# Eight wide expert chunks run between the drain slots of the graph layer, from counts of 9 of the 16 pairs

**Profiler page.** The page is one execution under the profiler, slowest core; times in us unless marked ns, Lnnn a source line. Parts: engine busy times, 40 slices in busy tenths (PEclk is TensorE's granted clock), DMA queues, the critical chain, the costliest instruction groups (busy, mean ns, idle before and its releaser), DMA issues.

```text
span 532.8 us, 16373 instructions
## 1 busy us (share of the span) xinstructions
PE 472.9 (89%) x4119; PEld 463.3 (87%) x4119; DVE 377.9 (71%) x1881; ACT 386.1 (72%) x1006; POOL 304.1 (57%) x332
## 2 busy tenths in 40 slices
PE   1799999899989999402999999999999999999993
PEld 1789999899989998301999999999999999999993
DVE  3599999779879997733566767767676766777661
ACT  2588888768878887101778787887878787878781
POOL 0372766765766777662365656565655656565654
PEclk9999999979999999555899999999999999999998
DMA  8678445424443431112122222222222221222200
GB/s 241 166 234 257 128 132 160 128 84 149 131 126 120 128 122 47 41 46 79 49 75 66 73 64 79 65 76 66 78 69 77 72 77 58 73 59 67 74 26 27
DMA packets 66664, 51.82 MB, mean 97 GB/s; under 512 B 10348, under 2 KB 62326, under 8 KB 66624
## 3 DMA queue, kind: packets, MB, share of 16 engines
q1 hardware_dynamic: 56560, 34.12, 22.6%
q0 software_dynamic: 9056, 17.07, 9.5%
q10 hardware_dynamic: 1008, 0.21, 0.2%
HBM read 30.53 MB, written 22.59 MB: 100 GB/s over the span
## 4 chain that ended last, share of the span: by engine, by line
PE 69%; issue 9%; POOL 9%; DVE 7%; DMA 2%; ACT 1%; POOLq 1%; ACTq 1%; DVEq 0%; SPq 0%
PE bank L1192 26%; PE bank L1180 17%; POOL rows_by_group L468 8%; PE bank L1175 5%; PE bank L1162 3%; PE bank L1061 3%; PE bank L1074 3%; PE bank L1079 3%; PE bank L1098 2%; PE bank L1089 2%; PE bank L1048 2%; PE bank L1039 1%; DMA bgb<-in_L_ffn_bg 1%; DVE st L694 1%; DVE row L687 1%
## 5 line engine op out<-in xcount | busy, mean ns | idle before, releaser
L483 POOL DMA_INDIRECT out_rows<-ob,out_ids x155 | 158.0, 1020 | 127.1 <-DVE ob L1012 79.9
L613 ACT ACTIVATE gT<-bank,wbuf 128x256 f32<-128x256 f32 (+1 forms) x368 | 132.2, 442 | 53.5 <-PE bank L1180 36.1
L468 POOL DMA_INDIRECT rows_by_group<-row,pos x128 | 123.8, 967 | 76.2 <-issue 31.6
L1192 PE MATMUL bank<-wbuf,gT 128*128 128x128 f32 x1240 | 153.3, 275 | 0.8 <-ACT gT L613 0.8
L1192 PEld LDWEIGHTS bank<-wbuf,gT 128*128 128x128 f32 x1240 | 145.9, 192 | 1.0 <-ACT gT L613 1.0
L1180 PE MATMUL bank<-xsT,w1buf 128*128 128x256 f32 x756 | 106.8, 290 | 0.1
L1180 PEld LDWEIGHTS bank<-xsT,w1buf 128*128 128x128 f32 x756 | 95.4, 192 | 0.5 <-issue 0.5
L1010 DVE COPY out_ids<-row_ids 128x2 uint32<-128x2 uint32 (+1 forms) x92 | 16.2, 176 | 86.0 <-PE bank L1192 86.0
L980 DVE TENSOR_SCALAR xs<-rows 128x128 f32<-128x128 f32 x155 | 47.7, 346 | 14.2 <-DMA rows<-rows_by_group 14.2
L525 ACT ACTIVATE z<-xin,bias,rstd 128x128 f32<-128x128 f32 x128 | 52.3, 481 | 0.5 <-DVE bias L722 0.5
L593 ACT ACTIVATE w1buf<-w_hl 128x512 fp32r x63 | 40.6, 644 | 15.1 <-DMA chunk_tab<-chunk_cols 14.4
(11 more groups left out here) (141 smaller groups left out, 849.0 us busy)
## 6 DMA issues: line engine op xcount, KB each, us to landing
rows<-rows_by_group SPq DMA_DIRECT2D x63, 132.0 KB
xin<-in_x SPq DMA_DIRECT2D x32, 256.0 KB, 3.0
ain<-in_adj SPq DMA_DIRECT2D x32, 256.0 KB
rows_by_group<-pad_rows SPq DMA_DIRECT2D x4, 924.0 KB, 5.5
out_rows<-ob,out_ids POOLq DMA_INDIRECT x155
rows_by_group<-row,pos POOLq DMA_INDIRECT x128, 2.6
rows<-rows_by_group SPq DMA_DIRECT2D x29, 66.0 KB
experts<-in_L_ffn_W SPq DMA_DIRECT2D x1, 1024.0 KB, 7.8
```

The source lines that it names most:

```text
L468: pool.indirect_dma_start(rows_dram, bass.IndirectOffsetOnAxis(ap=pos[:, q // 2, g:g + 1], axis=0), row[:, q, b], None).then_inc(s_scat[q] ...
L483: pool.indirect_dma_start(out, bass.IndirectOffsetOnAxis(ap=out_ids[:, m, j:j + 1], axis=0), ob[:, m, j], None, bounds_check=TOKENS - 1, o ...
L613: last = act.activation(gT[:, t, s, h, 0:size], ps_h[t][s][:, h, 0:size], ACT.Gelu, bias=wbuf[:, m, s, PACK - HT + h:PACK - HT + h + 1])
L1192: last = pe.matmul(ps_y[t][:, j], gT[:, t, s, h, j * P:(j + 1) * P], wbuf[:, m, s, HID + h * P:HID + (h + 1) * P], start=s + h == 0, stop= ...
```

**Timings so far.**

| | before |
|---|---|
| median of 3 runs | 537.04 us (536.29 to 541.75) |
| profiled execution (the page's span; no other time of it is given) | 532.8 us |
| TensorE busy | 472.9 us (89%) |
| ScalarE busy | 386.1 us (72%) |
| VectorE busy | 377.9 us (71%) |
| GpSimd busy | 304.1 us (57%) |

**Computes.**

```python
# graph layer, per graph: xh = layernorm(x)
h = layer_norm(xh, gamma, beta)
x = x + xh + relu((adj @ h) @ W_rel + b_rel + h @ W_root)
# experts, per token: xn = layernorm(x)
_, idx = top_k(xn @ Wg + bg, 2)
mask = one_hot(idx, 8).sum(-2)
h = gelu(einsum('td,edh->teh', xn, W1) + b1, approximate=False)   # 128 -> 256
y = einsum('teh,ehd->ted', h, W2) + b2                            # 256 -> 128
x = x + xn + einsum('ted,te->td', y, mask)
```

**Change tried.** Once pair 9 is counted, VectorE forms a first table: the first eight full chunks of 256 rows. Their rows are read once the first 18 units are scattered. These eight early chunks stand in the programs of VectorE, ScalarE and TensorE between the last slots of the first part and behind them; what they took is left out of the table of the other 84 chunks. That table's steps are spread among the early chunks on VectorE. Wide chunks are now 64, narrow ones 28. The transposes of a chunk go to one PSUM bank where a bank is still in use or where the loop turns over. On GpSimd the copy of the token ids for a unit stands behind the scatters of the unit before; scatters of results still come after all scatters of rows.

```diff
-NARROW = NG + 1
+NARROW = NG
 WIDE = (HALVES - NARROW + 1) // 2
 CHUNKS = WIDE + NARROW
+EARLY = 8
+EARLY_PAIRS = 9
+LATE_WIDE = WIDE - EARLY
...
+def xs_bank(k, q):
+    return q % 2 if q < C_DEEP - 1 and not (isinstance(k, int) and k == 0) else 0
...
-            sp.wait_ge(s_tbd, 1)
-            sp.dma_start(chunk_tab[0:1, :].rearrange("o (c v) -> o c v", v=4), chunk_cols[0:CHUNKS, 0:4])\
-                .then_inc(s_tbm, 16)
+            chunk_rows = chunk_tab[0:1, :].rearrange("o (c v) -> o c v", v=4)
+            sp.wait_ge(s_ted, 1)
+            sp.dma_start(chunk_rows[:, 0:EARLY], early_cols[0:EARLY, :]).then_inc(s_tbm, 16)
             sp.wait_ge(s_tbm, 16)
             sp.wait_ge(s_pad, 16 * (A_DEEP - LOADS))
             for q in range(A_DEEP):
-                sp.wait_ge(s_scat[q], 16 * UB * A_LOOPS)
+                sp.wait_ge(s_scat[q], 16 * UB * ((2 * EARLY_PAIRS - 1 - q) // A_DEEP + 1))
...
             for q in range(LATE, C_DEEP):
                 load_rows(0, q)
+            sp.wait_ge(s_tbd, 1)
+            sp.dma_start(chunk_rows[:, EARLY:CHUNKS], chunk_cols[EARLY:CHUNKS, 0:4]).then_inc(s_tbm, 16)
+            sp.wait_ge(s_tbm, 32)
+            for q in range(A_DEEP):
+                sp.wait_ge(s_scat[q], 16 * UB * A_LOOPS)
...
-            def scatter(k, q):
-                n, pair = A_DEEP * k + q, A_DEEP // 2 * k + q // 2
+            def place_ids(k, q):
                 if unit(k, q, A_DEEP):
                     pool.wait_ge(s_scat[q], 16 * UB * k)
                 pool.sem_inc(s_turn_pool, 1)
                 pool.tensor_copy(row_u[:, q, :, ID], tok_ids[:, bass.ds(UB * A_DEEP * k + UB * q, UB)])\
                     .then_inc(s_rid, 1)
+            def scatter(k, q):
+                n, pair = A_DEEP * k + q, A_DEEP // 2 * k + q // 2
                 pool.wait_ge(s_rid, n + 1)
                 pool.wait_ge(s_pos, pair + 1)
                 pool.sem_inc(s_turn_pool, 1)
...
                                             bass.IndirectOffsetOnAxis(ap=pos[:, q // 2, g:g + 1], axis=0),
                                             row[:, q, b], None).then_inc(s_scat[q], 16)
-            for q in range(A_DEEP):
-                scatter(0, q)
-            with pool.Fori(1, A_LOOPS) as k:
+            def scatters(k):
                 for q in range(A_DEEP):
                     scatter(k, q)
+                    if q + 1 < A_DEEP:
+                        place_ids(k, q + 1)
+                    elif unit(k + 1, 0):
+                        place_ids(k + 1, 0)
+            place_ids(0, 0)
+            scatters(0)
+            with pool.Fori(1, A_LOOPS - 1) as k:
+                scatters(k)
+            scatters(A_LOOPS - 1)
...
+            slots(A_LOOPS, range(2))
             act.wait_ge(s_tbm, 16)
             act.wait_ge(s_exp, 16 * EXPERT_LOADS)
             act.wait_ge(s_b2, 2)
-            chunk_slots(0)
-            with act.Fori(1, C_LOOPS + 1) as k:
+            chunk_slots(0, [LATE])
+            slots(A_LOOPS, range(2, A_DEEP))
+            act.activation(gelu_warm[:, :], zero_g[:, 0:1], ACT.Gelu)
+            chunk_slots(0, range(LATE + 1, C_DEEP))
+            act.wait_ge(s_tbm, 32)
+            chunk_slots(1)
...
+            def early_table():
+                dve.wait_ge(s_cnt, EARLY_PAIRS)
+                dve.tensor_tensor(cnt_e[:, :], ps_r[:, 0], wide_base, ALU.subtract).then_inc(s_te, 1)
...
+                dve.wait_ge(s_te, 13)
+                with nc.allow_low_precision(reason="whole numbers below 2^24, summed in float32"):
+                    dve.tensor_reduce(early_cols[:, :], picked[:, 0:4], AX.X, ALU.add).then_inc(s_ted, 1)
+                yield
...
+            def late_table():
+                dve.wait_ge(s_cnt, UNITS // 2)
+                step(dve.tensor_tensor(cnt[:, :], ps_r[:, 0], late_base[:, :], ALU.subtract))
+                yield
+                settled()
+                step(dve.tensor_scalar(cnt_up[:, :], cnt[:, :], float(P - 1), None, ALU.add))
+                yield
+                settled()
...
+                dve.wait_ge(s_tbd, 1)
+                dve.tensor_scalar(repeated[:, :], ident, chunk_cols[:, 4:5], None, ALU.mult).then_inc(s_rep, 1)
+                yield
...
+            def drops():
+                dve.wait_ge(s_repb, 1)
+                dve.tensor_tensor(drop[:, :, :], tab[:, None, T_ROW:T_ROW + CJ].to_broadcast([P, P, CJ]),
+                                  ps_rep[:, :, None].to_broadcast([P, P, CJ]), ALU.is_lt).then_inc(s_rep, 1)
...
+            def chunk_slots(k, qs=range(C_DEEP), table=None):
+                for q in qs:
                     if chunk(k, q):
                         e, g = value(number(k, q), 1, E - 1), value(number(k, q), 3, NG - 1)
                     if chunk(k, q, 4):
                         finish(*back(k, q, 4, C_DEEP))
+                    for _ in range(3):
+                        next(table or iter(()), None)
                     if chunk(k, q):
                         prepare(k, q, e, g)
+                    for _ in range(3):
+                        next(table or iter(()), None)
                     if chunk(k, q, 1):
                         low_part(*back(k, q, 1, C_DEEP))
-            chunk_slots(0)
-            with dve.Fori(1, C_LOOPS + 1) as k:
+                    for _ in range(3):
+                        next(table or iter(()), None)
+            slots(0)
+            with dve.Fori(1, A_LOOPS - 1) as k:
+                slots(k)
+            slots(A_LOOPS - 1, early=early_table())
+            slots(A_LOOPS, range(2))
+            dve.wait_ge(s_tbm, 16)
+            dve.wait_ge(s_b2, 2)
+            for q in range(2, 5):
+                chunk_slots(0, [LATE + q - 2])
+                slots(A_LOOPS, [q])
+            slots(A_LOOPS, range(5, A_DEEP))
+            chunk_slots(0, [LATE + 3])
+            table = late_table()
+            chunk_slots(0, range(LATE + 4, LATE + 7), table)
+            for _ in table:
+                pass
+            chunk_slots(0, [LATE + 7])
+            drops()
+            dve.wait_ge(s_tbm, 32)
+            chunk_slots(1)
...
             def chunk_transpose(k, q):
                 n, t, nt = number(k, q), q % 2, tiles(k, q)
                 pe.wait_ge(s_xs, n + 1)
-                if chunk(k, q, 2):
-                    pe.wait_ge(s_xsL, n - 1)
+                if chunk(k, q, 1):
+                    one_bank = q in (0, C_DEEP - 1) or isinstance(k, int) and k == 0
+                    pe.wait_ge(s_xsL, n if one_bank else n - 1)
                 for j in range(nt):
-                    last = pe.transpose(ps_xs[t][:, j * P:(j + 1) * P], xs[:, t, j], ident)
+                    last = pe.transpose(ps_xs[xs_bank(k, q)][:, j * P:(j + 1) * P], xs[:, t, j], ident)
...
+            slots(A_LOOPS - 1)
+            slots(A_LOOPS, range(2))
+            for q in range(2, 6):
+                chunk_slots(0, [LATE + q - 2])
+                slots(A_LOOPS, [q])
+            chunk_slots(0, range(LATE + 4, C_DEEP))
+            pe.wait_ge(s_rep, 1)
+            pe.matmul(ps_rep, ones_f[:, :], repeated[:, :], start=True, stop=True).then_inc(s_repb, 1)
+            pe.wait_ge(s_rep, 3)
+            chunk_slots(1)
```

More of the change, by code:

```diff
@@ L70 @@
 T_VALS = T_BASE + NG
-T_PAIR = T_VALS + 5 * NG
+T_EARLY = T_VALS + 5 * NG
+T_PAIR = T_EARLY + 1
 T_SINGLE = T_PAIR + 1
@@ L78, in tiles @@
 def tiles(k, q):
-    return 1 if q % 3 == 1 and (not isinstance(k, int) or k > 0 or q >= C_DEEP - BUFS) else CJ
-NARROW_CHUNKS = slice(C_DEEP - 2 - LATE, CHUNKS, 3)
+    return 1 if q % 3 == 1 and (not isinstance(k, int) or k > 0) else CJ
+NARROW_CHUNKS = slice(EARLY + 1, CHUNKS, 3)
 def constants():
@@ L99, in constants @@
     narrow[NARROW_CHUNKS] = True
-    assert narrow.sum() == NARROW == C_DEEP // 3 * C_LOOPS + 1 and 2 * WIDE + NARROW >= HALVES
-    t[:, T_PAIR] = np.where(narrow, -1, np.cumsum(~narrow) - 1)
+    early = np.arange(P) < EARLY
+    assert narrow.sum() == NARROW == C_DEEP // 3 * C_LOOPS and 2 * WIDE + NARROW >= HALVES
+    assert EARLY == C_DEEP - LATE and EARLY_PAIRS * 2 * UB * P - NG * (C - 1) >= (EARLY - 1) * C + 1
+    t[:, T_EARLY] = np.where(early, np.arange(P), -1)
+    t[:, T_PAIR] = np.where(narrow | early, -1, np.cumsum(~narrow) - 1 - EARLY)
     t[:, T_SINGLE] = np.where(narrow, np.cumsum(narrow) - 1, -1)
@@ L234, in build @@
         pos = sb("pos", [P, 4, PB], U32)
+        cnt_e = sb("cnt_e", [P, NG], I32)
+        full_i = sb("full_i", [P, NG], I32)
+        full = sb("full", [P, NG])
+        e_end = sb("e_end", [P, NG])
+        e_beg = sb("e_beg", [P, NG])
+        e_in = sb("e_in", [P, 2, NG])
+        e_at = sb("e_at", [P, NG])
+        e_left = sb("e_left", [P, NG])
+        taken = sb("taken", [P, NG])
+        late_base = sb("late_base", [P, NG])
+        early_cols = sb("early_cols", [P, 4], I32)
         cnt = sb("cnt", [P, NG])
@@ L292, in build @@
         ps_xs = [bank[0][:, 0:C], bank[7][:, 0:C]]
+        ps_rep = bank[7][:, C:C + P]
```

(209 more changed lines are left out.)

25 lines of the change are left out of this document (6 added, 19 removed).

**Predicted.** TensorE was taken to bound the time from 260 us on, and before that a hole where only GpSimd works. Gain 22.5 - 1.5 - 10 + 3 - 2 = 12 us gives 525 us, range 515 to 534.

**After the run.** The edit cost 2.0% of the run time.

The changed kernel took 548.13 us (median of 4 runs, 546.42 to 548.61) where the kernel before took 537.63 us (4 runs, 536.29 to 541.75): ratio 1.020, 95% interval 1.0161 to 1.0239. It is 10.5 us slower; the profiled span grew from 532.8 to 544.5 us.

The account below looks back on a forecast made before the run.

Parts of the forecast that it names:

- The work moved into the hole: Between the two parts: eight early chunks move about 22.5 us of TensorE work; one wide chunk for a narrow returns 1.5.
- The strained hole: Before the expert part: positions at 235 us or later and table at about 253 put the first late chunk 10 us later.
- The clock: At the start of the expert products, run at half clock before: some 3 us come back.
- The step that failed: Expert part: TensorE, busy in all of 260 us at full clock from 260 us on, bounds the time.
- 2 go to the bank shared at loop ends and the early table: Loop ends and early table: the shared bank and that table together cost 2 us.
- The way named for a slower result: Before the late chunks: early chunks delay positions and table 25 us, not 10, ending at 540; slower by over 1%: 0.07.

**Why the prediction was right and wrong.**

**The main cause.** The changed kernel is slower because VectorE's loop over the expert chunks now stands elsewhere in its program, and at that place each turn waits for instructions: 2.9 us from the branch to the next instruction where it was 0.3, five times. TensorE, which had not idled once in 260 us, then idles 2.3 to 2.5 us a turn and runs its next products slower (2.17 us for twelve matmuls that else take 1.41, at a granted clock of 0.69 from 343.5 to 346.5 us); a turn takes 38.08 us in place of 34.98, some 16 us in all. With 86 semaphore increments that nothing waits for put ahead of the loop on VectorE, the changed kernel took 535.84 us, not 548.13; the kernel before with 42 of them, in idle time, took 555.42 us, not 537.87. By my count the 86 give the loop the same place within 128 instructions as in the kernel before, and the 42 the place that the changed kernel has; that 128 is the measure is an assumption that both results fit. In the two slow kernels instruction packets went on moving in the expert part (19 and 17 from 370 to 500 us); in the kernel before, and in the changed kernel with the 86 increments, none moved there.

The Trainium skill (Runtime: NRT & Kernel Launch, section Instruction fetch mechanics) says that a taken branch whose target is not in the two pages at hand must wait for a DMA fetch of the target's page. The trace agrees: 1.78 us without work, and 19 packets in some three and a half turns. It gives pages of 16 KiB; here the packets measured about 8 KB each (0.16 MB / 19).

**The work moved into the hole: right.** The prediction said that about 22.5 us of TensorE's work move into the hole between the two parts and 1.5 come back for the extra wide chunk, 21 net. With the loop put right by the 86 increments, the changed kernel took 260.5 us from the first transposes of the 84 late chunks to the end; the 92 chunks before took 532.8 - 251.47 = 281.3 us from the first product, from where on TensorE worked without a gap. That is 20.8.

**The strained hole: right in kind, too small.** The prediction expected that VectorE, with early chunks to prepare, would have the positions of the last rows at 235 us or later, the table of the late chunks at 253, and the first late chunk 10 us later than before. The positions came at 231.9, the table at 255.0, the first late transposes at 267.9 us, 16.5 after the first expert product of the kernel before (251.5). The term was short by 6.5 us. It also held that the scatters would end 5 us later; the last one started as before (242.36 and 242.54). Some luck is in the 16.5: counted from the gates of unit 30 (the product with Wg for the last unit but one, ahead of all chunk work on TensorE), the start came 20.3 us later (60.6 and 40.4), and the first part was 3.8 us shorter in the execution that was profiled. Whether the change shortened it or chance did is not shown.

What set the start is not settled. It was not the scatters, and not the table alone: with the table formed at once, and so done 13.7 us sooner, the first late transposes came 60.6 us after the gates of unit 30 in both kernels. TensorE waited for the low part that VectorE makes of each chunk between its transposes and its first product, 20.1 us in the changed kernel and 19.7 with the table formed at once, at other chunks. That kernel, with its loop at the good place too, took 531.0 us.

**The clock: wrong.** Three microseconds were to come back from the clock. TensorE waited 4.84 us ahead of the first late transposes, its granted clock was 0.81 from 260 to 270 us, and the product behind them took 2.91 us, as the first one before (2.90).

**The step that failed** is the one that let the expert part go on as before, "busy in all of 260 us at full clock". The sum took nothing off it but "2 go to the bank shared at loop ends and the early table"; it had no term for what the loop itself costs when its place in the program moves, and that cost 16 us. The PSUM bank that transposes share at loop ends, though the waits ended there by name, was not the reason: with two banks in turn the kernel still took 545.18 us. Put together: 21 moved, 16.5 lost at the start, nothing back from the clock and 16 at the turns makes 11.5 slower; 10.5 was measured.

The loop is not all of the miss. With it put right the kernel took 535.84 us beside 537.87, a difference that the interval (ratio 0.9908 to 1.0018) does not tell from none, where 12 us had been forecast: the start, 6.5 us later than put, and the 3 us of clock took the most of that, and the 86 increments themselves held the start up by 2.3. The way named for a slower result was a delay of 25 us in place of 10. The table did come 25.8 us later than before (255.0 and 229.1), but the start 16.5, and that alone would have made nothing slower.

What stays open: which places in the program are good, and what the start of the late chunks waits for first. Only two places were tried, the one that the loop has in the kernel before and the one that it has in the changed kernel, as counted within 128 instructions; the rule behind them is not known from these runs. That the early chunks pass through one PSUM bank was not varied.

**What to carry to other kernels.**

Code put ahead of a hardware loop moves the loop in its engine's program, and a loop that ran without fetching can begin to fetch at each turn: after any such edit, compare the time from the loop's branch to the next instruction and the packets of the instruction queue before blaming the edit's own work. When a wait of the bottleneck engine is put down to a buffer, ask why its releaser was late: here the idle "issue" time of VectorE, 1.78 us ahead of a loop's register step, showed the cause, and the bank was only the last link. When a long gap is filled with work, look for the next thing that gates the far side of it, and test it: here the scatters ended as before and the start still came 16.5 us later, and the table, which looked like the gate, brought nothing forward when it came 13.7 us sooner.

**What the runs showed of the hardware.**

Forty-two semaphore increments that lie in idle time, and compute nothing, made a kernel 17.6 us slower (555.42 us beside 537.87), by way of instruction fetches at six turns of one engine's loop. The increments themselves are not free on VectorE where nothing hides them: 86 of them moved the step behind them 2.3 us beyond an idle time of 4.5 us, so I estimate about 80 ns each by (2.3 + 4.5) / 86. The wait at a turn was nearly the same in both kernels that had it: 1.78 us without work in the changed kernel, 1.85 us in the kernel before with 42 increments.
